# The second half's upper rows load by the router's count of full tiles, and the last two images leave from SyncE's queue

## The edit

The tensor of counts becomes `real_stores`, two counts for each parity: one up to the seventh expert as before, one up to the eighth. VectorE works out the four numbers in five small steps and a copy, where it took eight steps and a copy for two. SyncE reads four values. It waits for the upper rows by the second pair of counts and not for all 86 stores; the wait for all 86 stands at the end of its program. The stores of the last two images go from GpSimd's program to SyncE's, behind the loads. The next to last is one transfer as before; the last is cut in two, 160 positions once 17 tiles are added and 128 positions once all 18 are.

```diff
-        low_stores = sb("low_stores", [P, 2], i32)
+        real_stores = sb("real_stores", [P, 2, 2], i32)
...
-            low = [sp.value_load(low_stores[0:1, r:r + 1], min_val=16, max_val=16 * NM) for r in range(2)]
+            low, real = [[sp.value_load(real_stores[0:1, r, e:e + 1], min_val=16, max_val=16 * NM) for r in range(2)]
+                         for e in range(2)]
...
             for r in range(2):
-                sp.wait_ge(y_stored[r], y_stores(1, r))
+                sp.wait_ge(y_stored[r], real[r])
             for t in range(TL):
                 n = TL + t
                 if t >= GRING:
                     sp.wait_ge(gt_ready, n - GRING + 1)
                 sp.dma_start(g12[:, n % GRING, 1, :], rows[1, :, t, :]).then_inc(g_loaded[n % GRING], 16)
+            for b in range(IB - 2, IB):
+                ends = [(b + 1) * S] if b < IB - 1 else [(TL - 1) * P, TL * P]
+                for s0, s1 in zip([b * S] + ends, ends):
+                    sp.wait_ge(f_added, TL + -(-s1 // P))
+                    sp.dma_start(out[IB + b].rearrange("(k p) s -> p k s", p=P)[:, :, s0 - b * S:s1 - b * S],
+                                 X[:, :, HALF + s0:HALF + s1]).then_inc(stored_end, 16)
             sp.wait_ge(stored, 16 * IB)
-            sp.wait_ge(stored_last, 16 * IB)
+            sp.wait_ge(stored_last, 16 * (IB - 2))
+            sp.wait_ge(stored_end, 16 * 3)
+            for r in range(2):
+                sp.wait_ge(y_stored[r], y_stores(1, r))
...
-            for b in range(IB):
+            for b in range(IB - 2):
                 pool.wait_ge(f_added, TL + -(-S * (b + 1) // P))
...
                 if h:
+                    counts = F["above"][:, 0:4].rearrange("p (r e) -> p r e", e=2)
                     for r, more in enumerate((0.25, -0.25)):
-                        count = F["above"][:, r:r + 1]
-                        link(v.tensor_scalar(count, end[:, E1 - 2:E1 - 1], 0.5, NM / 2 + more, ALU.mult, ALU.add))
-                        link(v.tensor_scalar(count, count, ROUND, None, ALU.add))
-                        link(v.tensor_scalar(count, count, ROUND, None, ALU.subtract))
-                        link(v.tensor_scalar(count, count, 16.0, None, ALU.mult))
-                    v.tensor_copy(low_stores[:, :], F["above"][:, 0:2]).then_inc(low_counted, 1)
+                        link(v.tensor_scalar(counts[:, r, :], end[:, E1 - 2:E1], 0.5, NM / 2 + more, ALU.mult, ALU.add))
+                    link(v.tensor_scalar(counts, counts, ROUND, None, ALU.add))
+                    link(v.tensor_scalar(counts, counts, ROUND, None, ALU.subtract))
+                    link(v.tensor_scalar(counts, counts, 16.0, None, ALU.mult))
+                    v.tensor_copy(real_stores[:, :, :], counts).then_inc(low_counted, 1)
```

More of the change, by code:

```diff
@@ L355, in metaformer @@
         f_ready, f_added, stored, stored_last = sem("f_ready"), sem("f_added"), sem("stored"), sem("stored_last")
+        stored_end = sem("stored_end")
         def tile_of(h, t):
```

## The program it belongs to

```
topk_scores, topk_idx = jax.lax.top_k(probs, TOP_K)          # TOP_K = 2 of 8 experts
topk_scores = topk_scores / jnp.sum(topk_scores, axis=-1, keepdims=True)
...                                                          # h = up * silu(gate), out_rows = h @ down, by expert
out = jnp.zeros_like(hs).at[token_slots].add(out_rows * scores_sorted[:, None])
x = x + out                                                  # then back to images
```

## Baseline

| | |
|---|---|
| median of three runs | 1230.15 us (1225.18 to 1233.59) |
| profiled execution, span from first to last instruction | 1232.3 us; no other time of this execution is given |
| TensorE matmul busy | 1052.6 us, 85% |
| VectorE busy | 732.0 us, 59% |
| ScalarE busy | 474.8 us, 39% |
| GpSimd busy | 385.1 us, 31% |
| moved by DMA | 261.60 MB, mean 212 GB/s |

### Profiler output for the unedited kernel

The page is one execution under the profiler, slowest core; times in us unless marked ns, Lnnn a source line. Parts: engine busy times, 40 slices in busy tenths (PEclk is TensorE's granted clock), DMA queues, the critical chain, the costliest instruction groups (busy, mean ns, idle before and its releaser), DMA issues. The chain is left out here.

```text
span 1232.3 us, 18131 instructions
## 1 busy us (share of the span) xinstructions
PE 1052.6 (85%) x5916; PEld 885.8 (72%) x5916; DVE 732.0 (59%) x1414; ACT 474.8 (39%) x987; POOL 385.1 (31%) x304
## 2 busy tenths in 40 slices
PE   6876797789879997797898999889878999999975
PEld 3554697779877786686797767667757888888853
DVE  5777667977556458866485434665448334443326
ACT  3361136422223245224512434733552344443333
POOL 1105136424431115112202333631331443334311
PEclk9976899799889998898989999999988999999985
DMA  8317158666785376656464356552671689986557
GB/s 284 131 54 264 62 168 286 212 216 224 258 269 175 131 272 211 242 187 254 171 240 155 137 203 232 196 193 91 227 257 64 214 323 332 360 327 217 182 215 257
DMA packets 93366, 261.60 MB, mean 212 GB/s; under 512 B 10024, under 2 KB 46856, under 8 KB 77408
## 3 DMA queue, kind: packets, MB, share of 16 engines
q1 hardware_dynamic: 58216, 172.60, 39.2%
q0 software_dynamic: 14912, 49.82, 11.4%
q10 hardware_dynamic: 20152, 38.02, 9.8%
HBM read 168.59 MB, written 91.82 MB: 211 GB/s over the span
## 5 line engine op out<-in xcount | busy, mean ns | idle before, releaser
L611 POOL TENSOR_TENSOR sb_ring<-sb_raw,sb_ring 128x1024 fp32r<-128x1024 f32 x48 | 127.3, 2658 | 249.8 <-ACT sb_ring L1179 222.0
L671 PE MATMUL ps<-sb_xnH,sb_ring 128*128 128x288 f32 x512 | 168.6, 329 | 38.7 <-POOL sb_ring L611 14.6
L964 PE MATMUL ps<-sb_w,sb_xtH 128*128 x344 | 152.8, 444 | 16.1 <-DVE sb_hh L1803 14.2
L634 POOL DMA_INDIRECT y_dram<-sb_ysb,sb_target x86 | 87.5, 1017 | 241.9 <-ACT sb_ysb L1260 224.7
L672 PE MATMUL ps<-sb_xnH,sb_ring 128*128 128x288 f32 x512 | 159.6, 312 | 0.0
L673 PE MATMUL ps<-sb_xnL,sb_ring 128*128 128x288 f32 x512 | 159.1, 311 | 0.0
L1796 DVE TENSOR_TENSOR sb_xtL<-ps,sb_xtH 128x512 fp32r<-128x512 f32 x86 | 59.4, 691 | 138.9 <-ACT sb_xtH L1240 128.5
L966 PE MATMUL ps<-sb_w,sb_xtH 128*128 x344 | 138.3, 402 | 0.0
L965 PE MATMUL ps<-sb_w,sb_xtL 128*128 x344 | 137.5, 400 | 0.0
L671 PEld LDWEIGHTS ps<-sb_xnH,sb_ring 128*128 128x128 f32 x512 | 104.2, 203 | 46.1 <-POOL sb_ring L611 15.6
L672 PEld LDWEIGHTS ps<-sb_xnH,sb_ring 128*128 128x128 f32 x512 | 104.7, 205 | 2.7 <-issue 2.6
(11 more groups left out here) (243 smaller groups left out, 2322.1 us busy)
## 6 DMA issues: line engine op xcount, KB each, us to landing
w_dram<-sb_ring SPq DMA_DIRECT2D x48, 1024.0 KB, 6.8
sb_w<-w_dram SPq DMA_DIRECT2D x48, 1024.0 KB
sb_ring<-w_dram SPq DMA_DIRECT2D x24, 1024.0 KB, 7.6
sb_raw<-in_w_ffn SPq DMA_DIRECT2D x24, 512.0 KB, 4.4
sb_raw<-in_w_ffn SPq DMA_DIRECT2D x48, 256.0 KB, 4.7
sb_X<-in_x SPq DMA_DIRECT2D x16, 576.0 KB, 8.7
xn_dram<-sb_XN ACTq DMA_DIRECT2D x18, 512.0 KB
sb_g<-y_dram ACTq DMA_DIRECT2D x18, 512.0 KB
```

The source lines that it names most:

```text
L611: pool.tensor_tensor(to[:, 1, :], raw[:, r % 2, :], to[:, 0, :].bitcast(f32), ALU.subtract)\
L634: pool.indirect_dma_start(y_dram[h], bass.IndirectOffsetOnAxis(ap=target[:, h, m:m + 1], axis=0), ysb[:, r, :], None).then_inc(y_stored[r] ...
L671: pe.matmul(out_ap, w[0], xh, start=start, stop=False)
L964: pe.matmul(PS[:, 1, :], xtH[:, i % 2, k, :], wh, start=k == 0, stop=False)
```

## Measured

The edit saved 0.69% of the run time.

The changed kernel takes 1225.76 us, the median of 12 runs (1222.17 to 1229.58), against 1233.8 us for 12 runs of the kernel before: ratio 0.9931, 95% interval 0.9911 to 0.9950, so 8.5 us less (6.2 to 11.0). The time lies in the stated range of 1220 to 1230, within 1% of before and on the forecast side.

A forecast was written before the change was run, and what follows sets the result against it. TensorE is busy 85% of the span, but two DMA links hold the end from 1192.05 to 1199.64. Gains 4.6 + 0 + 0.4 + 0.2 = 5.2 us, subtracted from 1230.15, give 1225.0 us, range 1220 to 1230.

The forecast's parts named there:

- The count of tiles: Second half: 41 of 43 tiles hold rows, so the upper-row wait is for the store of tile 83.
- Term 1: Start of the combine: VectorE starts at about 1192.4 instead of 1197.49, gain 4.6 us, ends 2.7 and 5.6.
- The charge for the fillers: At the first upper-row loads: the stores of tiles 84 and 85 share the DMA engines, half a store, 0.3 us.
- The round robin: DMA engines alternate packets between queues, so the first load runs at half rate beside store 84, losing 0.65 us.
- Rival (a): Start of the combine: late release (4.58 us) and loads sharing with filler traffic, 1227.3 us; chance 0.22.
- Term 2: The 18 tiles of the combine: the 3.2 us loss in the crowded stretch moves along unchanged, gain 0.
- Rival (b): Tiles 9 to 17: earlier loads undo the crowded stretch's stalls, giving back 3.2 us, 1221.8 us; chance 0.06.
- Term 3: The last two images, stored from SyncE's queue: their data ends at 1227.95 against 1228.3, gain 0.4 us.
- Term 4: VectorE's counts: three fewer steps take off 0.57 us, of which 0.2 us reaches the end through TensorE.
- (c): Count of tiles is 43, so the wait ends as before, 1229.6 us; chance 0.05.
- (d): SyncE's last image stores: issues block on a backed-up queue, up to 5.95 us each, 1230.7 to 1240 us; chance 0.05.
- The base: The median of the runs before, 1230.15 us, from which the forecast gain of 5.2 us was subtracted.

## Afterwards

### Why the prediction was right or wrong

**The count of tiles** was right: in every profile with the new wait the first load is issued 2.8 us behind the store of tile 83, and so 5.2 us before the old release.

**Term 1**, 4.6 us, was right: 5.0 to the first `gt` and 5.0 to the third (7.7 to 2.9 and 7.8 to 2.6 us behind the store of 85). Of the two rows for issue to release, 2.79 and 4.58 us, the nearer one held: 2.78 us. The charge for the fillers, 0.3 us, is about what the first load shows: from its issue to the `gt` that waits for it pass 2.85 to 3.1 us in the eight profiles where it meets the store of tile 84, and 2.65 to 2.85 us in the three where it meets none, 0.24 us less in the mean. The round robin of the Trainium skill's page "DMA: Bandwidth & Descriptors" (Queues, rings and completion order), worth 0.65 us by itself in the prediction, does not show in that size; whether the engines take turns so, no run here shows. Rival (a) did not come true.

**Term 2**, nothing, held on the mean of two runs each: 21.9 us before, 21.7 after. Rival (b) did not happen, and its counterargument, that the bytes do not fit, is borne out by the run with four images fewer.

**Term 3** is the step that failed, by size: 0.4 us forecast, 3.5 to 3.6 measured. The prediction looked at data flow alone and took the "3.3 us of closing wait" as fixed, to the point of naming 3.3 us there as a sign of being right; measured were 0.2, and this part is worth 3.1 us. It was GpSimd's DRAIN, started with the last image store on GpSimd, which ended 2.8 us after SyncE had seen the last landing. The chain of waits had ended in a row on GpSimd's queue, which the prediction did not follow to its instruction:

```profile
1224.92 0.77 POOLq L149
```

The other part, the data, came out right by two errors that nearly cancel. The data ends at 1222.8, 3.1 us behind the last add, where before it ended 3.6 us behind: 0.5 us for the 0.4 forecast. But image 6 begins to flow 0.9 us after SyncE's issue (1218.43 to 1219.35), not 1.5, and so 0.6 us sooner than forecast; and both images then need 3.5 us, not 3.06. With the last image whole they need 3.1 (1218.5 to 1221.65 in the timed run), so this is the cut, which the prediction had as a help and which costs about 0.3 at the end. The 1.5 us was a misreading: the earlier trace rows has 82 GB/s already at 1195.75, 0.9 us after the issue at 1194.84, when only SyncE's queue moved data, and the full flow from 1196.4 on. So on the same kind of transfer SyncE's data starts sooner than GpSimd's, 0.9 against 1.1 us; the prediction's sentence that the rows do not agree with that order does not hold.

**Term 4**, 0.2 us, was right. The steps and the copy take 1.28 us (953.70 to 954.98) instead of 1.68, 0.40 less where 0.57 was forecast, since the steps that are left take a little longer (0.17 us on four numbers, 0.15 on one); and between the starts of the transposes (L961) and the first gate matmul (L975) of the tile behind the router's last step lie 0.35 us instead of the 0.54 of the earlier trace rows:

```profile
956.64 0.60 PE L961 MATMUL ps<-sb_mats,sb_xs 128*128 128x128 f32 x4
956.99 0.48 PE L975 MATMUL ps<-sb_w,sb_xtH 128*128 x1
```

From these transposes to those of the next tile TensorE needs 4.8 us in both profiles of the kernel after and 5.0 in both of the kernel before. In the total it cannot be seen. SyncE's four value loads took 2.5 us (1144.7 to 1147.2) where two took 1.1, so the two added ones cost 1.4 us and not under one, but SyncE then waited 19.8 us for the low rows, so nothing of it shows. Rivals (c) and (d) did not come: SyncE's three stores took 0.39 to 0.72 us to issue.

**The base.** 1230.15 us from three runs was low against the medians of larger sets, 1233.8 (12 runs, these three among them), 1234.6 (29) and 1232.8 (23). The error of the gain, some 3 us too little, and that of the base, 3.7 us too low, nearly cancel, by luck. The prediction also set a span, 1232.3, beside run times; a run's time is 2.1 us longer than its span in the kernel after, so that execution lay some 4 us above the median and not 2.15. The sum does not use it. And from 1192.05 to 1199.64 it is not so that no engine computes: VectorE works from 1197.49 on the earlier trace rows; what the two DMA links hold is the start of tile 2.

### What to carry to other kernels

Ask of every kernel's end which engine's closing instruction ends last, not only which data lands last: here the data had landed 2.8 us before GpSimd was through with its closing. Give the last work to an engine that closes cheaply: SyncE's DRAIN took 0.007 us, ScalarE's and VectorE's 0.73, GpSimd's 5.9 or more. A wait on a fixed count can be replaced by one on a count from the data, and is worth just the distance between the two releases, until the next engine's own last work; here ScalarE's.

### What was not expected of the hardware

GpSimd's DRAIN took 5.9 us with its last transfer 3.7 us back, 6.5 us with the issue of 512 bytes in it and 6.5 to 7.4 us with that of a 590 KB image, while SyncE's took 0.007 us in every run. And 1024 runs of 640 and 512 bytes moved at 290 to 360 GB/s where 512 runs of 1152 bytes moved mostly at 370 to 400, so that the cut, which lets most of the last image start 0.6 us sooner, lost 0.3 us.
